# Mixture dispatch in a two-layer network: the last eight of 32 token groups are scattered inside the expert loop

## The diff under test

- Dispatch sends only the first 24 groups (192 scatters). The rows of the last eight groups stay in SBUF, in the ring, with their target rows.
- The ring has 12 groups instead of eight, and a third set of target rows.
- The slot table lists first, for each expert, the slots that rows of the first 24 groups fill wholly, and then the others. At least 41 of the 72 slots are in the first part.
- In `experts` GpSimd sends the 64 late scatters between the scatters of the results: eight ahead of the first slot, then one or two ahead of each slot up to slot 36. The load of slot 41 waits until all 64 have landed.
- The loops of the dispatch are unrolled wholly, GpSimd's expert loop for at least 38 slots, SyncE's for at least 42.
- Memory is carved anew: the ring and its targets outlive the dispatch, and `hidden` and `y` of the experts move partly into other regions.

```diff
-AHEAD = 8
+AHEAD = 12
+LATE = 8
...
+SENT_EARLY = GROUPS - LATE
+LATE_SLOTS = 38
+FULL_SLOTS = 2 * SENT_EARLY * G * P // SLOT - (EXPERTS - 1)
...
+    def scatter(self, pool, where, ring, n, t, k):
+        return pool.indirect_dma_start(
+            out=self.sorted,
+            out_offset=bass.IndirectOffsetOnAxis(ap=where[:, n % AHEAD // BATCH, n % BATCH * G + t, k:k + 1], axis=0),
+            in_=ring[:, n % AHEAD, t, :], in_offset=None)
...
-            def free_rows(eng, n, u, pace):
-                if not isinstance(n, int) or n >= AHEAD:
-                    eng.wait_ge(sent[u], (n - u) * (2 * G * 16 // AHEAD))
+            def free_rows(eng, n, pace):
+                if n >= AHEAD:
+                    eng.wait_ge(sent[n % AHEAD], n // AHEAD * (2 * G * 16))
...
-                    engine_loop(pool, GROUPS, AHEAD, [(send, 0)])
+                    for n in range(SENT_EARLY):
+                        placed.ready(pool, n + (BATCH - 1 - n % BATCH))
+                        pool.sem_inc(paced_pool, 1)
+                        for t in range(G):
+                            for k in range(2):
+                                self.scatter(pool, where, ring, n, t, k).then_inc(sent[n % AHEAD], 16)
...
+                        if n == SENT_EARLY - 1:
+                            dve.tensor_tensor(early, sofar, base, ALU.subtract)
...
-                    engine_loop(dve, GROUPS, 8, [...], peel=2 * AHEAD)
+                    engine_loop(dve, GROUPS, GROUPS, [...], peel=GROUPS)
...
+                    c(dve.tensor_scalar(early, early, 1.0 - SLOT, None, ALU.add))
+                    above(early, slots[:, 0:EXPERTS])
+                    c(dve.tensor_tensor(total, sofar, base, ALU.subtract))
+                    above(total, total)
...
+                    c(dve.tensor_tensor(done, slot_no.unsqueeze(2).to_broadcast([P, SLOTS, 2 * EXPERTS]),
+                                        ends.unsqueeze(1).to_broadcast([P, SLOTS, 2 * EXPERTS]), ALU.is_ge))
...
                     def load(s, u):
+                        if isinstance(s, int) and s == FULL_SLOTS:
+                            sp.wait_ge(late_sent, 16 * 2 * G * LATE)
                         at = sp.value_load(self.start[0:1, bass.ds(s, 1)], ...)
...
-                    engine_loop(sp, SLOTS, 8, [(load, 0)], peel=8)
+                    engine_loop(sp, SLOTS, 8, [(load, 0)], peel=FULL_SLOTS + 1)
...
+                    def send_late(lo, hi):
+                        for j in range(lo, min(hi, 2 * G * LATE)):
+                            self.scatter(pool, where_late, ring, SENT_EARLY + j // (2 * G), j // 2 % G, j % 2
+                                         ).then_inc(late_sent, 16)
+
                     def send(s, u):
+                        if isinstance(s, int) and s < LATE_SLOTS:
+                            send_late(2 * G + (3 * s + 1) // 2, 2 * G + (3 * s + 4) // 2)
                         mixed.ready(pool, s)
...
-                    engine_loop(pool, SLOTS, 8, [(send, 0)])
+                    send_late(0, 2 * G)
+                    engine_loop(pool, SLOTS, 8, [(send, 0)], peel=LATE_SLOTS)
```

More of the change, by code:

```diff
@@ L113, in give_work, with split_work, give_scratch @@
         self.work_ctx.close()
+    def split_work(self, held):
+        self.give_work()
+        self.held = self.work_ctx.enter_context(self.nc.sbuf_tensor("pending", [P, held], F32))
+        self.scratch_ctx = ExitStack()
+        self.scratch = self.scratch_ctx.enter_context(self.nc.sbuf_tensor("scratch", [P, 2 * NC_ * P - held], F32))
+    def give_scratch(self):
+        self.scratch_ctx.close()
     def sem(self, name):
@@ L141, in __call__ @@
             n *= d
-        words = n if dt in (F32, I32, U32) else (n + 1) // 2
+        words = n if dt in (F32, I32, U32, F32R) else (n + 1) // 2
         ap = self.base[0:parts, self.at:self.at + words]
@@ L1108 @@
 NOWHERE = float(1 << 20)
-AHEAD = 8
+AHEAD = 12
+LATE = 8
 REGION = NP_ * NC_ + SLOT
 BATCH = 4
+SENT_EARLY = GROUPS - LATE
+LATE_SLOTS = 38
+PENDING = AHEAD * G * 2 + AHEAD * G * ROW
+FULL_SLOTS = 2 * SENT_EARLY * G * P // SLOT - (EXPERTS - 1)
 class BatchFlow(Flow):
@@ L1158, in combine_and_dispatch @@
         small = Carve(self.small_rest)
-        before = chip.work[:, 12288:].rearrange("p (s g e) -> p s g e", s=RING, g=G)
-        work = Carve(chip.work[:, 0:12288])
+        chip.split_work(PENDING)
+        held, work = Carve(chip.held), Carve(chip.scratch)
+        self.where, self.ring = where, ring = held(AHEAD // BATCH, BATCH * G, 2, dt=U32), held(AHEAD, G, ROW)
+        reused = work(RING * G * E)
+        before = reused.rearrange("p (s g e) -> p s g e", s=RING, g=G)
+        closing = Carve(reused)
         T, BT = TILES, BATCH * G
@@ L1172, in combine_and_dispatch @@
             chip.tag = "l0_route"
-            ring = work(AHEAD, G, ROW)
             token_norm = Norm(chip, work, (EPS_LN,), banks=(2, 2), depth=AHEAD, by_act=2, by_root=True, zn=ring[:, :, :, 0:E])
@@ L1185, in combine_and_dispatch @@
             below_f, below, ones = work(P), work(P, dt=BF16), work(P, dt=BF16)
-            lane8, base, sofar, zeros = (work(EXPERTS) for _ in range(4))
-            copy_no, where = work(T), work(2, BT, 2, dt=U32)
+            lane8, base, sofar = (work(EXPERTS) for _ in range(3))
+            copy_no = work(T)
             picked, bounded, counted, placed = (BatchFlow(chip, k) for k in ("picked", "bounded", "counted", "placed"))
@@ L1194, in combine_and_dispatch @@
             steps, slot_no = work(steps_of), work(SLOTS)
-            fills, slots, ends, skip = work(EXPERTS, steps_of), work(EXPERTS), work(EXPERTS), work(EXPERTS)
-            done, expert, start = work(SLOTS, EXPERTS), work(SLOTS), work(SLOTS)
+            early, no_fills = work(EXPERTS), work(2 * EXPERTS)
+            fills, total, wrapped = closing(EXPERTS, steps_of), closing(EXPERTS), closing(SLOTS)
+            slots, ends, skip, bases = (closing(2 * EXPERTS) for _ in range(4))
+            done, expert, start = closing(SLOTS, 2 * EXPERTS), closing(SLOTS), closing(SLOTS)
             pad_at, settled = work(EXPERTS, dt=I32), chip.sem("settled")
@@ L1220, in by_expert, with half @@
                 return v.unsqueeze(1).to_broadcast([P, BT, EXPERTS])
-            def half(u):
-                return ring[:, u // BATCH * BATCH:(u // BATCH + 1) * BATCH, :, :].rearrange("p n g w -> p (n g) w")
-            def free_rows(eng, n, u, pace):
-                if not isinstance(n, int) or n >= AHEAD:
-                    eng.wait_ge(sent[u], (n - u) * (2 * G * 16 // AHEAD))
+            def half(n):
+                first = n % AHEAD // BATCH * BATCH
+                return ring[:, first:first + BATCH, :, :].rearrange("p n g w -> p (n g) w")
+            def free_rows(eng, n, pace):
+                if n >= AHEAD:
+                    eng.wait_ge(sent[n % AHEAD], n // AHEAD * (2 * G * 16))
                     eng.sem_inc(pace, 1)
@@ L1272, in _ @@
                                        pattern=[[1, P]], channel_multiplier=-1).then_inc(made, 1)
-                    def send(n, u):
-                        placed.ready(pool, n + (BATCH - 1 - u % BATCH))
+                    for n in range(SENT_EARLY):
+                        placed.ready(pool, n + (BATCH - 1 - n % BATCH))
                         pool.sem_inc(paced_pool, 1)
@@ L1278, in send @@
                             for k in range(2):
[L1279 to L1283, removed]
-                    engine_loop(pool, GROUPS, AHEAD, [(send, 0)])
+                                self.scatter(pool, where, ring, n, t, k).then_inc(sent[n % AHEAD], 16)
                     for u in range(AHEAD):
-                        pool.wait_ge(sent[u], 16 * 2 * G * GROUPS // AHEAD)
+                        pool.wait_ge(sent[u], 16 * 2 * G * SENT_EARLY // AHEAD)
                 @block.vector
@@ L1300, in _ @@
                     dve.memset(ones, 1.0)
-                    dve.memset(zeros, 0.0)
+                    dve.memset(no_fills, 0.0)
                     dve.memset(carry, 1.0).then_inc(cleared, 1)
@@ L1317, in gate @@
                                                      ALU.mult))
-                        dve.wait_ge(before_in[u], 2 * n + (16 - 2 * u))
+                        dve.wait_ge(before_in[n % RING], 16 * (n // RING + 1))
                         dve.sem_inc(paced, 1)
                         gated.ready(dve, n)
-                        added.done(dve.tensor_tensor(group(n), group(n), before[:, u, :, :], ALU.add))
+                        added.done(dve.tensor_tensor(group(n), group(n), before[:, n % RING, :, :], ALU.add))
                     def stats(n, u):
@@ L1325, in stats @@
                         dve.sem_inc(paced, 1)
-                        token_norm.stats(dve, group(n), n, u)
+                        token_norm.stats(dve, group(n), n, n % AHEAD)
                     def apply(n, u):
-                        free_rows(dve, n, u, paced)
-                        token_norm.apply(dve, group(n), n, u)
```

(98 more changed lines are left out.)

## What the kernel has to compute

```python
logits = xt @ Wr + br
top_p, top_idx = jax.lax.top_k(softmax(logits), 2)
weights = top_p / top_p.sum(axis=-1, keepdims=True)
xn = layernorm(xt)
h = gelu(einsum('end,edh->enh', xn * ln_g + ln_b, W1) + b1)      # d 128, h 512
y = einsum('enh,ehd->end', h, W2) + b2
out = (weights[:, :, None] * take(y, top_idx)).sum(axis=1)
```

## Baseline

| what | value |
|---|---|
| time, median of 3 runs | 2243.78 us |
| the three runs | 2243.34, 2243.78, 2256.92 us |
| span of the profiled execution (first to last instruction) | 2252.9 us |
| own time of the profiled execution | not recorded apart from the three above |
| PE busy | 1768.2 us (78%) |
| DVE (VectorE) busy | 1463.0 us (65%) |
| ACT (ScalarE) busy | 1255.6 us (56%) |
| POOL (GpSimd) busy | 1185.7 us (53%) |
| mean granted TensorE clock | 0.856 |

### One profiled run, no edit

One profiled execution on the slowest core, in us unless ns is written; L12 is line 12 of the kernel. 1 busy time (PEld: TensorE's weight loads), 2 busy tenths in 40 slices (PEclk: granted clock), 3 DMA queues, 4 the chain that ended last, 5 costly groups with the idle time before them and its releaser, 6 DMA issues. The chain is left out here.

```text
span 2252.9 us, 48349 instructions
## 1 busy us (share of the span) xinstructions
PE 1768.2 (78%) x11055; PEld 1519.2 (67%) x11055; DVE 1463.0 (65%) x6046; ACT 1255.6 (56%) x3198; POOL 1185.7 (53%) x1844
## 2 busy tenths in 40 slices
PE   6967798896655540899999998477866579999995
PEld 5956688884443340799999998345864357878884
DVE  6965899966876651344444443798238977777776
ACT  5765999953443320556656655344446656655554
POOL 5865777740577777355555555788546520002220
PEclk9989999985555555899999999688986879999998
DMA  4021444422222144322222221773752100000004
GB/s 155 0 76 50 126 121 122 122 62 67 67 81 81 53 137 91 83 75 74 75 78 75 76 77 36 228 224 112 147 123 61 51 1 0 0 0 0 0 0 150
DMA packets 247581, 177.99 MB, mean 79 GB/s; under 512 B 93415, under 2 KB 213541, under 8 KB 247468
## 3 DMA queue, kind: packets, MB, share of 16 engines
q1 hardware_dynamic: 230060, 142.71, 23.6%
q0 software_dynamic: 17408, 34.00, 4.6%
HBM read 123.76 MB, written 54.97 MB: 79 GB/s over the span
## 5 line engine op out<-in xcount | busy, mean ns | idle before, releaser
L1597 POOL DMA_INDIRECT choices<-y,small x288 | 286.1, 993 | 220.5 <-ACT y L1627 150.2
L1279 POOL DMA_INDIRECT sorted_tokens<-work x256 | 249.6, 975 | 138.2 <-issue 77.5
L1660 PEld LDWEIGHTS banks<-w,hidden 128*128 128x128 f32 x2304 | 268.1, 192 | 5.5
L1660 PE MATMUL banks<-w,hidden 128*128 128x128 f32 x2304 | 268.5, 275 | 0.0
L1710 PEld LDWEIGHTS banks<-small 128*128 128x128 f32 x1536 | 193.2, 191 | 62.1 <-issue 32.2
L1710 PE MATMUL banks<-small 128*128 128x128 f32 x1536 | 225.3, 283 | 11.8 <-ACT small L1744 8.6
L1791 POOL COPY work_again<-small 128x128 f32 x128 | 38.3, 299 | 349.5 <-DVE small L1774 349.5
L388 PE MATMUL banks<-ident,small 128*128 128x128 f32 x640 | 119.6, 305 | 121.7 <-ACT small L375 77.4
L1701 PE MATMUL banks<-ab_tiles,small 128*128 (+1 forms) x768 | 210.2, 384 | 1.0 <-DVE small L1974 1.0
L1627 ACT ACTIVATE y<-y,small 128x128 f32<-128x128 f32 x288 | 92.3, 391 | 196.3 <-DVE y L1568 196.3
L375 ACT ACTIVATE small<-small 128x128 f32<-128x128 f32 x384 | 161.7, 483 | 32.4 <-POOL small L352 31.2
(11 more groups left out here) (267 smaller groups left out, 4562.7 us busy)
## 6 DMA issues: line engine op xcount, KB each, us to landing
small<-L_conv_protein_pair SPq DMA_DIRECT2D x128, 256.0 KB
rows<-sorted_tokens SPq DMA_DIRECT2D x72, 262.0 KB, 2.8
ab_tiles<-choices SPq DMA_DIRECT2D x32, 512.0 KB, 3.9
work_again<-L_conv_protein_pair SPq DMA_DIRECT2D x32, 512.0 KB, 7.5
x_tiles<-x SPq DMA_DIRECT2D x32, 256.0 KB, 3.7
work<-x SPq DMA_DIRECT2D x32, 256.0 KB, 2.8
after_mixture<-x_tiles SPq DMA_DIRECT2D x32, 256.0 KB, 2.2
work_again<-after_mixture SPq DMA_DIRECT2D x32, 256.0 KB, 2.7
```

Source lines behind the costliest of these rows:

```text
L1279: pool.indirect_dma_start(out=self.sorted, out_offset=bass.IndirectOffsetOnAxis(ap=where[:, u // BATCH, u % BATCH * G + t, k:k + 1], axis= ...
L1597: pool.indirect_dma_start(out=self.out, out_offset=bass.IndirectOffsetOnAxis(ap=where[:, u, t:t + 1], axis=0), in_=y[:, u % 4, t, :], in_o ...
L1660: last = pe.matmul(out[:, t * P:(t + 1) * P], hidden[:, u % 2, h, t * P:(t + 1) * P], w2[:, u % 2, h * P:(h + 1) * P], start=h == 0 and t ...
```

## A guess before measuring

The prediction took GpSimd's indirect scatters to bound the dispatch and TensorE to set the expert loop: 2243.8 - 76 (experts start earlier) + 7 (what comes back) = 2175 us, range 2158 to 2203.

## On the chip

Change in run time: -2.6%.

The changed kernel takes 2188.98 us (median of 4 runs, 2186.40 to 2202.52) against 2250.35 us for the kernel before in the runs beside it: ratio 0.974, 95% interval 0.9709 to 0.9772. It is faster by 2.6%, and 2188.98 us lies in the range of 2158 to 2203 us, 14 us above the 2175 that was named.

A forecast was written before the change was run, and what follows sets the result against it.

The forecast's parts named there:

- scatters leave one behind the other: Dispatch: GpSimd's indirect scatters bound it at 1.28 us each; with 192 of them GpSimd ends at 826 us.
- The ring of twelve frees VectorE: Dispatch: the last normalization waits for group 19, not 23, about 41 us earlier; last placement near 800 us.
- The slot table grows from 6.5 to 12 us: End of the dispatch: the closing table is wider, say 12 us against 6.5 before.
- The dispatch ends near 830 us: Dispatch end, padding included: near 830 us, so the experts start about 76 us earlier.
- GpSimd falls back 0.1 to 0.3 us a slot: Expert loop: late scatters cost 1.92 us against 1.87 idle; lag 4 to 11 us over 37 slots.
- slot 41 waits 0 to 8 us: Experts: slot 41 is loaded only when all late scatters have landed, a stall of 0 to 8 us.
- The danger that late scatters slow every GpSimd operation by a third: Slots 0 to 40: operations slow by over a third, time about 2250 us; chance 0.04 slower by over 1%.

## Looking back

### Why the prediction was right, and where it was off

The main cause of the gain is that 64 of the 256 token scatters left the dispatch, whose end GpSimd set with them. The dispatch fell from 390.7 to 318.8 us. With all 256 scatters put back, and the ring of twelve, the straight code and the new slot order kept, it took 391.5 us and the kernel 1.0024 of the time before (0.9999 to 1.0049). The forecast reasoned so: scatters leave one behind the other, 1.28 us each, and 192 of them end 82 us sooner. That step held: from the start of the dispatch the last one was issued 78.6 us sooner.

- *The ring of twelve frees VectorE, so that its chain does not take over.* Held. The last normalization was to start 41 us sooner; from the start of the dispatch it came 36 us sooner (825.3 - 517.1 = 308.2 before, 782.0 - 510.0 = 272.1 after). The scatter that it waited for, sent at 776.1 us, took 5.6 us to land while the experts' weights were being loaded (DMA share 1.10 from 770 to 780 us); before the change it was one of 2.6 us. With the ring back at eight groups, and the late scatters kept, the dispatch took 349.6 us. So the ring is a condition of the gain, worth 31 us of the 72, though nothing by itself.
- *The slot table grows from 6.5 to 12 us.* Nearly: 10.1 us (796.25 to 806.38).
- *The dispatch ends near 830 us on the clock of the trace before, 76 us sooner.* The term was mis-sized: 72.0 us, the end coming at 835.9 on that clock (828.7 + 7.2). The forecast gave GpSimd's last scatter 2.3 us to land, and named SyncE's 9.5 us of issuing the padding but no time for it to land. Eight writes of 262 KB fill the DMA engines at the very moment when GpSimd's last early scatters go out: the last six of these landed 8.7 to 10.4 us after their start, and SyncE waited 10.7 us for the padding. The trace before held this already: a scatter sent there at 853.5 us, while the padding went out, took 10.2 us to land, and only because scatters went on for 50 us more, the last of them landing within 2.5 us, did it cost nothing. With the padding written in the experts instead the dispatch took 312.6 us, 78.1 less than before, and the last scatters landed within 3.0 us. (A second kernel with the changed kernel's dispatch took 314.7, so moving the padding is worth between 2 and 6 us.) Moving only the wait gave 315.9 in its one run, and the last scatters landed as late as the padding. A GpSimd row ends long before its data lands: the row of the last early scatter is over at 819.5 us, and the barrier opened at 828.7. The Trainium skill says so too ("Perfetto Trace Analysis", section "DMA Instruction — SWDGE (GPSIMD)": the profiler's end is when descriptors are written, not when data has moved); here the trace agrees, with 0.96 us a row and 2.4 us to landing in the median, 10.4 at most.
- *GpSimd falls back 0.1 to 0.3 us a slot, and slot 41 waits 0 to 8 us.* This is the step that was most off: the experts grew by 14.7 us, not by 7. GpSimd took 28.64 us for four slots (1080.70 to 1109.34), 7.16 a slot against TensorE's 6.77, so it lost 0.39 us a slot and about 14 us by slot 36. The forecast set 1.92 us of late scatters against 1.87 us of idle time a slot; but 0.30 us of that idle time is the gap that stands ahead of every scatter in the traces, so only 1.57 were free, and the same numbers give 0.35 us a slot. The last late scatter was issued at 1109.0 us, SyncE issued the load of slot 41 at 1112.0, and the rows were there 3.1 us later: TensorE stood 10.5 us. Then it ran at the lower of its two clocks at first, so that slot 42 came 13.1 us late. With fifteen instead of eight late scatters ahead of the first slot, where GpSimd otherwise waits 10.0 us for results, the wait was gone and the experts took 506.9 us, as before the change. About 2 us more were lost at the start, where the transposes of slot 2 came 11.8 us after the first load instead of 9.7 (10.3 with the fifteen); TensorE waited 1.65 us for the rows of slot 1 instead of 0.38, and no run shows why.
- *The danger that late scatters slow every GpSimd operation by a third.* It did not come: the result scatters kept a median of 984 to 985 ns (983 before), and the late ones had 962, where the token scatters of the kernel before had 958.

So the forecast of 69 us less was 57 by the stages: 4 to 5 us too much gain from the dispatch, 7 to 8 too little loss in the experts. The two misses go the same way and add up. No run has both remedies, the fifteen scatters ahead and the padding in the experts, so what they give together is not shown.

### What to carry to other kernels

When the engine that ends a stage has work that only part of the next stage needs, order the next stage by need and move the rest there; but check that the stage's second-latest chain (here normalization, table and padding, held by the ring) moves with it. Count the moved work against the new deadline at its measured rate: a surplus of 0.39 us a slot, which a buffer hides, still adds up to 14 us at the one wait that needs the last piece, and work put into the idle time ahead of the first result is free. A stage's end includes the landing of its writes, so keep bulk writes that nobody needs yet away from the last small ones.

### What the runs showed of the hardware that was not expected

A scatter that lands in 2.3 us otherwise took up to 10.4 us in the changed kernel while the padding filled the DMA engines (share 1.07 to 1.24 from 810 to 825 us), though it goes out on another queue, GpSimd's. And a wait of 10.5 us cost TensorE 13.1: these stretches of the changed kernel (busy time of PE, PEld, DVE, ACT and POOL, granted clock, DMA share, GB/s) show the clock fall during it.

```profile
1040.00:1100.00 60.00, 60.00 (x430) 55.62 (x429) 28.12 (x89) 35.68 (x79) 45.98 (x47) 1.00 0.29 82
1104.50:1115.00 10.50, 0.09 (x1) 0.00 (x0) 1.62 (x5) 1.28 (x4) 8.06 (x9) 0.76 0.28 78
1115.00:1121.00 6.00, 5.89 (x19) 4.88 (x20) 1.72 (x5) 2.74 (x5) 4.48 (x6) 0.57 0.68 188
1121.00:1160.00 39.00, 39.00 (x282) 36.21 (x282) 16.41 (x52) 21.06 (x47) 22.59 (x23) 1.00 0.28 80
```

TensorE had been busy without a break at the full clock of 2.4 GHz, then idle for 10.5 us; the granted clock of 0.57 behind it is mostly the lower level of 1.2 GHz, and the four transposes of slot 41 took 1.11 us instead of 0.60. The Trainium skill names the same two levels ("TensorE: Matmul & The Clock Gate", section "Part 1: The HAM clock gate"); the 1.00 of the stretches on both sides agrees, and so does the 0.50 from 1110 to 1115 us, while TensorE waited.
